# First rows transposed row by row into eight banks, two products ahead of the second half, gate rows taken from x by columns

**Profile.** One profiled execution on the slowest core, in us unless ns is written; L12 is line 12 of the kernel. 1 busy time (PEld: TensorE's weight loads), 2 busy tenths in 40 slices (PEclk: granted clock), 3 DMA queues, 4 the chain that ended last, 5 costly groups with the idle time before them and its releaser, 6 DMA issues.

```text
span 2175.0 us, 37794 instructions; the slowest of 8 cores (2155.6 to 2175.0 us)
## 1 busy us (share of the span) xinstructions
PE 2090.7 (96%) x10418; PEld 1042.8 (48%) x10418; DVE 1707.7 (79%) x1976; ACT 1022.8 (47%) x1533; POOL 1125.4 (52%) x662
## 2 busy tenths in 40 slices
PE   3799999999999999999999999999999999999998
PEld 3345754848574444444444444444444444444443
DVE  6766456464748899988888999898888669999996
ACT  4465323222225555555555555555542036666663
POOL 4456146362605555555555554655553426666665
PEclk9888899999999999999999999999999999999999
DMA  9966368777693465653332332424327753455554
GB/s 258 224 115 133 89 131 156 150 140 162 148 232 124 131 180 130 163 143 110 131 119 107 117 131 93 148 76 131 116 96 234 250 171 101 146 162 178 163 168 194
DMA packets 154455, 323.52 MB, mean 149 GB/s; under 512 B 30736, under 2 KB 96400, under 8 KB 142480
## 3 DMA queue, kind: packets, MB, share of 16 engines
q1 hardware_dynamic: 140048, 287.55, 42.1%
q0 software_dynamic: 14208, 33.56, 11.0%
HBM read 270.72 MB, written 88.08 MB: 165 GB/s over the span
## 4 chain that ended last, share of the span: by engine, by line
PE 77%; DVE 9%; issue 6%; DMA 5%; POOL 1%; SPq 1%; ACT 1%; DVEq 0%; ACTq 0%; POOLq 0%
PE bank L928 28%; PE bank L1046 17%; PE bank L832 10%; PE bank L826 7%; PE bank L998 4%; PE bank L967 4%; PE bank L946 4%; DMA ws<-wip 3%; DVE bank L1367 1%; DVE wsum L1394 1%; PE bank L954 1%; DVE hop L1414 1%; DMA X<-xnt 1%; PE bank L777 1%; DMA xs<-xtp 1%
## 5 line engine op out<-in xcount | busy, mean ns | idle before, releaser
L928 PE MATMUL bank<-X,wsum 128*128 128x512 f16 x2048 | 495.5, 379 | 6.5 <-ACT cb L1747 6.5
L1731 ACT ACTIVATE ebig<-bank,biasc 128x512 bf16<-128x512 f32 x512 | 336.9, 687 | 331.8 <-PE bank L946 322.7
L1046 PE MATMUL bank<-hb,dw 128*128 128x512 bf16 x1792 | 388.0, 379 | 0.9 <-ACT da L1794 0.6
L928 PE MATMUL bank<-X,raw 128*128 128x512 f16 x1536 | 373.9, 379 | 7.4 <-DVE cb L1405 3.5
L928 PEld LDWEIGHTS bank<-X,wsum 128*128 128x128 f16 x2048 | 199.9, 98 | 256.5 <-issue 21.3
L832 PE MATMUL bank<-X,ws 128*128 128x512 f16 x1344 | 320.3, 394 | 2.1 <-DVE ws L1158 1.0
L1962 POOL TENSOR_TENSOR tsum<-tsum,ebig 128x2048 f32<-128x2048 f32 x64 | 270.3, 4223 | 81.8 <-ACT ebig L1731 81.8
L1046 PEld LDWEIGHTS bank<-hb,dw 128*128 128x128 f16 x1792 | 174.7, 98 | 213.9 <-issue 5.2
L928 PEld LDWEIGHTS bank<-X,raw 128*128 128x128 f16 x1536 | 149.5, 98 | 195.9 <-issue 21.0
L832 PEld LDWEIGHTS bank<-X,ws 128*128 128x128 f16 x1344 | 134.1, 101 | 167.1 <-issue 43.9
L826 PE MATMUL bank<-ws,X 128*128 128x256 f16 x1792 | 209.9, 280 | 0.4 <-DVE ot L1236 0.3
(11 more groups left out here) (136 smaller groups left out, 2988.1 us busy)
## 6 DMA issues: line engine op xcount, KB each, us to landing
raw<-guq SPq DMA_DIRECT2D x64, 1024.0 KB, 6.8
dw<-dwq SPq DMA_DIRECT2D x64, 512.0 KB, 5.2
hops<-hop SPq DMA_DIRECT2D x32, 896.0 KB, 3.9
hb<-hops SPq DMA_DIRECT2D x56, 512.0 KB, 8.0
ws<-wip POOLq DMA_DIRECT2D x96, 256.0 KB, 10.0
xt<-xb SPq DMA_DIRECT2D x16, 1024.0 KB, 16.7
vd<-ot SPq DMA_DIRECT2D x64, 128.0 KB, 4.7
xs<-xtp SPq DMA_DIRECT2D x32, 256.0 KB, 3.7
```

Source lines behind the costliest of these rows:

```text
L928: mm = e.matmul((two if k in (2, 7, 4) else one)[:, :], src[:, o + c * 128:o + c * 128 + 128], self.xop[GOP[k]][:, c * 512:c * 512 + 512], ...
L1046: mm = e.matmul((two if k in (2, 7, 4) else one)[:, :], self.dw[m % 8][:, o + c * 128:o + c * 128 + 128], self.hb[r % 2][k][:, c * 512:c * ...
L1731: e.activation(self.ebig[:, kb * 512:kb * 512 + 512], self.psc[n % 2][:, :], AF.Exp, bias=self.biasc[:, c:c + 1], scale=SCALE).then_inc(se ...
```

**Timings so far.**

| what | value |
|---|---|
| time, median of 3 runs (lowest to highest) | 2180.11 us (2178.2 to 2180.49) |
| the profiled execution: time, span of its slowest core | 2176.63 us, 2175.0 us |
| spans of the eight cores | 2155.6 to 2175.0 us |
| granted TensorE clock, mean, cores 0 to 7 | 0.99, 0.991, 0.979, 0.979, 0.992, 0.991, 0.989, 0.992 |
| busy: TensorE, VectorE, ScalarE, GpSimd | 2090.7, 1707.7, 1022.8, 1125.4 us |
| chain of work that ended last: TensorE, VectorE, no visible wait, DMA | 77%, 9%, 6%, 5% |

**Task.**

```python
xn  = layernorm(x)
xa  = layernorm(xn) * ln_w + ln_b                 # second norm, inside attention
q, k, v = split(xa @ W_in)                        # 16 heads of 128, D = 2048
q, k = rope(q), rope(k)                           # first 64 channels, interleaved pairs
attn = softmax(q k^T / sqrt(128)) v @ W_out + xn
ffn  = (silu(xn @ Wg^T) * (xn @ Wu^T)) @ Wd^T     # I = 8192, weights dequantised
out  = x + attn + ffn
```

**Modification.** Tiles 0 to 3 are transposed singly, each as soon as it is scaled, into eight banks (eight column blocks each); chunks 8 to 15 follow as before, also over eight banks. The identity matrix is loaded behind the first tile, with a semaphore of its own. Chunks 16 to 31 come in one piece before unit 4, behind the first two products (units 0 to 3). VectorE, not GpSimd, makes the weight sums of the first two parts; GpSimd scales tiles 4 to 7. The spilled rows, their transposing reads, and the waits on them are gone: `rest_vector` now makes the normalised rows in a tile `xn` from `xtp` (x by columns), ScalarE writes its f16 copy, GpSimd adds it to x. Rows 8 to 15 are loaded later (`BLOCK1`), and their statistics and transposes move with them. The product with the cosines is made in place in `rraw`, behind the product that turns it on TensorE.

```diff
+BLOCK1 = {(0, 10): (8, 9), (0, 12): (10, 11), (1, 4): (12,), (1, 8): (13,), (1, 12): (14,), (3, 2): (15,)}
...
 def first_sync(self, e):
-        for t in range(4):
+        self.load_x(e, 0)
+        e.dma_start(out=self.idf[:, :], in_=self.d["idf"][:, :]).then_inc(self.s_idf, 16)
+        for t in range(1, 4):
             self.load_x(e, t)
...
-        for t in range(4):
-            e.wait_ge(self.s_xn, t + 1)
-            self.spill_x(e, t, t)
-        e.wait_ge(self.s_tr, 16)
-        for t in (8, 9, 10, 11):
-            self.load_x(e, t)
...
 def proj_sync(self, e):
+                if (s, x) in BLOCK1:
+                    for t in BLOCK1[s, x]:
+                        if t == 8:
+                            e.wait_ge(self.s_tr, 32)
+                            e.wait_ge(*self.loaded(3, 2))
+                        if t == 15:
+                            e.wait_ge(self.s_tr, 48)
+                        self.load_x(e, t)
...
 def tensor(self, e):
-                if s == 0 and x < 4:
-                    if x == 0:
-                        e.wait_ge(self.s_xra, 4)
-                        e.wait_ge(self.s_xrp, 4)
-                    for n in range(16 + 4 * x, 20 + 4 * x):
+                if s == 0 and x == 4:
+                    e.wait_ge(self.s_xrp, 6)
+                    for n in range(16, 32):
                         self.chunk_tensor(e, n)
...
 def first_tensor(self, e):
-        e.wait_ge(self.s_const[0], 48)
-        e.wait_ge(self.s_xra, 2)
-        e.wait_ge(self.s_xrp, 2)
-        for n in range(16):
+        e.wait_ge(self.s_idf, 16)
+        for t in range(4):
+            e.wait_ge(self.s_xrp if t % 2 else self.s_xra, t // 2 + 1)
+            for c in range(8):
+                m = e.transpose(self.bank[c][:, t * 128:(t + 1) * 128], self.xt[t][:, c * 128:(c + 1) * 128],
+                                self.idf[:, :])
+                if t == 3:
+                    m.then_inc(self.s_tr, 1)
+        for n in range(8, 16):
             self.chunk_tensor(e, n)
...
+    def first_weights(self, e, p):                          # VectorE, p = 0, 1
+        w = lambda i: self.wpos(p, i)[:, :]
+        e.wait_ge(*self.loaded(p, 0))
+        e.wait_ge(*self.loaded(p, 2))
+        e.tensor_sub(w(7), w(1), w(5)).then_inc(self.s_S[7], 1)
+        e.wait_ge(*self.loaded(p, 3))
+        e.wait_ge(self.s_S[7], p + 1)
+        e.tensor_add(w(5), w(5), w(4)).then_inc(self.s_S[5], 1)
+        self.sum_weights(e, p, 6)
...
 def keep_scalar(self, e, s, what, g):
-        elif g == 0:
-            e.wait_ge(self.s_xd[0], 32)
...
 def first_pool(self, e):
-        for t in range(3):
-            self.back_pool(e, t)
-        self.row_pool(e, 5)
-        self.back_pool(e, 3)
-        self.row_pool(e, 7)
-        for p in range(2):
-            self.sum_pool(e, p, 7)
-            self.sum_pool(e, p, 5)
+        for t in range(4, 8):
+            self.row_pool(e, t)
         for b in range(4):
             self.load_w(e, 2, b)
...
 def turn_pool(self, e, s, r):
-        if n >= 2:
-            e.wait_ge(self.s_ro, n - 1)
-        e.tensor_mul(self.ra[n % 2][:, :], self.rraw[g][:, :], self.cos[:, o:o + 512]).then_inc(self.s_ra, 1)
+        e.wait_ge(self.s_tu, n + 1)
+        e.tensor_mul(self.rraw[g][:, :], self.rraw[g][:, :], self.cos[:, o:o + 512]).then_inc(self.s_ra, 1)
```

More of the change, by code:

```diff
@@ L91, with count_of @@
 AT = [[BEHIND[8 * u + c] for c in range(8) if 8 * u + c in BEHIND] for u in range(448)]
-QSTAT = {u + 4 * i + q: (t0 + i, q) for u, t0, n in ((10, 8, 6), (44, 14, 2)) for i in range(n) for q in range(4)}
+QSTAT = {u + 4 * i + q: (t0 + i, q) for u, t0, n in ((16, 8, 7), (48, 15, 1)) for i in range(n) for q in range(4)}
 SCALE_AT = {u + 2: t for u, (t, q) in QSTAT.items() if q == 3}
+BLOCK1 = {(0, 10): (8, 9), (0, 12): (10, 11), (1, 4): (12,), (1, 8): (13,), (1, 12): (14,), (3, 2): (15,)}
 LATE_T = {}
 for _i in range(8):
[L98 to L104, removed]
+    for _u, _n in ((36, 32), (56, 48)):
+        LATE_T[(_u + _i) // 14, (_u + _i) % 14] = [_n + 2 * _i, _n + 1 + 2 * _i]
 def by_vector(n):
-    return (n + 1) // 2
+    return n % 2 == 1 if n < 16 else n < 32 and n % 4 == 3
+def count_of(n):
+    return len([m for m in range(n + 1) if by_vector(m) == by_vector(n)])
 def chunk_of(n):
@@ L122 @@
 XR = [14 * s + x for s, xs in ((5, (1, 5, 9)), (6, (1, 7)), (7, (1, 7)), (8, (1, 7)), (9, (1, 7)), (10, (1, 7)),
[L123 to L128, removed]
+                               (11, (1, 5, 9)), (12, (7, 11)), (13, (1, 5, 9)), (14, (1, 7)), (15, (1, 5, 9)),
+                               (16, (1, 7)), (17, (1, 5, 9)), (18, (1,))) for x in xs]
+WIDE = {14 * 4 + 8: 0, 14 * 11 + 13: 1}
+XLOAD = {max(u - 12, XR[i - 3] + 7 if i >= 3 else 0, {1: 69, 16: 170}.get(i, 0)): i for i, u in enumerate(XR)}
+XMAKE = {u: i for i, u in enumerate(XR)}
+XADD = {u + 2: i for i, u in enumerate(XR)}
 XSTORE = {u + 3: i for i, u in enumerate(XR)}
-XMAKE = {u: i for i, u in enumerate(XR)}
 XLN = [11, 11, 10, 0]
[L133 to L138, removed]
+XSN = [11, 11, 10, 0]
+ROW_AT = [2, 4, 5, 0, 6, 3, 1, -1, -2, 4, 5, 0, 6, 3, 2, 4]
 class Program:
@@ L167, in __init__ @@
         d["out"] = nc.dram_tensor("out", [D, 1024], F32, kind="ExternalOutput").ap()
-        internal("xns", [1024, D], F16)
         internal("xnt", [128, ND, 1024], F16)
@@ L220, in __init__ @@
         self.sin = at("sin_sb", [128, S], F32, 186112)
-        self.xnr = [at(f"xnr{i}", [128, D], F16, o) for i, o in enumerate(
-            (202496, 206592, 218880, 222976, 194304, 198400))]
+        self.xs = [at(f"xs{i}", [128, 512], F32, o) for i, o in enumerate((194304, 196352, 220928))]
+        self.xn = at("xn", [128, 512], F32, 198400)
+        self.tb = [at(f"tb{i}", [128, 512], F16, 200448 + 1024 * i) for i in range(2)]
         self.bt = [[at(f"bt{j}{i}", [128, 128], F32, o + 512 * i) for i in range(4)]
                    for j, o in enumerate((196352, 198400))]
-        self.tb = [at(f"tb{i}", [128, 512], F16, 200448 + 1024 * i) for i in range(2)]
         self.pa = [at(f"pa{i}", [128, 512], F32, 202496 + 2048 * i) for i in range(2)]
@@ L229, in __init__ @@
         self.rraw = [at(f"rraw{i}", [128, 512], F16, 218880 + 1024 * i) for i in range(2)]
-        self.ra = [at(f"ra{i}", [128, 512], F16, 220928 + 1024 * i) for i in range(2)]
         self.rs = at("rs", [128, 512], F32, 222976)
@@ L233, in __init__ @@
         self.sqb = [at(f"sqb{i}", [128, 512], BF16, 227072 + 1024 * i) for i in range(2)]
-        self.xs = [at(f"xs{i}", [128, 512], F32, o) for i, o in enumerate((194304, 196352, 198400))]
-        self.xt = [at(f"xt{t}", [128, D], F32, 210688 if w is None else x1[w]) for t, w in enumerate(ROW_AT)]
+        self.xt = [at(f"xt{t}", [128, D], F32, {-1: 210688, -2: 194304}.get(w) or x1[w]) for t, w in enumerate(ROW_AT)]
         self.xop = self.X[1]
@@ L285, in __init__ @@
         self.s_const = [sem(f"s_const{i}") for i in range(3)]
+        self.s_idf = sem("s_idf")
         self.s_vconst = sem("s_vconst")
@@ L302, in __init__ @@
         self.s_tv = sem("s_tv")
-        self.s_xn = sem("s_xn")
-        self.s_xna = sem("s_xna")
-        self.s_xd = [sem(f"s_xd{i}") for i in range(5)]
+        self.s_xa = sem("s_xa")
+        self.s_xh = sem("s_xh")
+        self.s_xt = [sem(f"s_xt{i}") for i in range(2)]
         self.s_t = {k: sem(f"s_t{k}") for k in (5, 6, 7, 4)}
@@ L505, in pass_x @@
             i = XSTORE[u]
-            e.wait_ge(self.s_xm, i + 1)
-            e.dma_start(out=self.d["xres"][i % 16, :, i // 16 * 512:i // 16 * 512 + 512], in_=self.xs[i % 3][:, :]
-                        ).then_inc(self.s_xo[i % 3], 16)
+            c, o = i % 16, i // 16 * 512
+            e.wait_ge(self.s_xh, i + 1)
+            e.dma_start(out=self.d["xnt"][:, c, o:o + 512], in_=self.tb[i % 2][:, :]).then_inc(self.s_xt[i % 2], 16)
+            e.wait_ge(self.s_xa, i + 1)
+            e.dma_start(out=self.d["xres"][c, :, o:o + 512], in_=self.xs[i % 3][:, :]).then_inc(self.s_xo[i % 3], 16)
         if u in XLOAD:
@@ L512, in pass_x @@
                 e.wait_ge(self.s_xo[i % 3], 16 * (i // 3))
-            if i in (1, 2, 16, 17):
-                e.wait_ge(self.s_bT, 2 * (i // 16) + 2)
+            if i in (1, 16):
+                e.wait_ge(self.s_bT, 2 * (i // 16) + 1)
             e.dma_start(out=self.xs[i % 3][:, :], in_=self.d["xtp"][i % 16, :, i // 16 * 512:i // 16 * 512 + 512]
                         ).then_inc(self.s_xl[i % 3], 16)
[L518 to L536, removed]
     def store_o(self, e, s, t, g):
@@ L558, in load_rows @@
         if i == 0:
-            e.wait_ge(self.s_xo[3], 512)
+            for z in range(2):
+                e.wait_ge(self.s_xt[z], 128)
+        if i == 3:
+            for z in range(2):
+                e.wait_ge(self.s_xt[z], 256)
         e.dma_start(out=self.xop[GOP[k]][:, :].rearrange("p (c t) -> p c t", c=8),
@@ L638, in load_xt @@
         if i == 0:
-            for z in range(4):
+            for z in range(3):
```

(172 more changed lines are left out.)

16 lines of the change are left out of this document (removed).

**Effect.** Change in run time: +0.85%.

The change made the kernel slower: 2200.76 us, median of 3 runs (2198.2 to 2202.2), against 2180.11 before, a ratio of 1.0085 with a 95% interval of 1.0046 to 1.0125. Measured again on another chip, the ratio was 1.0059 (1.0041 to 1.0077). The forecast was 2166 us.

The account below looks back on a forecast made before the run. TensorE was taken to bound the kernel as a whole, but its idle time at the start to be what the change could win: 15 us gained less 1 us for rows loaded later, from 2180.11 to 2166 us, range 2151 to 2178.

Parts of the forecast that it names:

- The start gains 15 us, and the lead survives.: Kernel start: third product at about 57 us instead of 72.0, 15 us gained; later weights land earlier, so the lead survives.
- Only the start has much to give, and later stages are off the path.: TensorE idles about 43 us in the first 78, 10 us in the next 112; later DMA savings are off the path.
- The cosine product behind the turn costs nothing much, since VectorE has slack.: Rope steps: 1.6 us of TensorE in each of 16 would lose 26 us (2192 us); VectorE's slack hides most; slower 0.08.
- 1 us for rows loaded later.: Rows 8 to 15, loaded later after the change: 1 us taken off the gain.
- The granted clock, which the range was widened for: Low clock of 0.84 in the second window may lengthen or shorten with the new start; only widens the range.

**Why the prediction was wrong.**

The main cause: the change won 16.7 us by the end of projection step 5 and lost 30.0 us in steps 6 to 19, for the most part by two new waits in TensorE's queue (21.1 us came back with both undone). The first is the cosine product made in place, which must wait for the turn on TensorE and so delays the GpSimd work queued behind it. The second is a gate row put ahead of the turn's product with the sines in VectorE's queue, in steps 13 and 17, where its load of x lands late. With the cosine product freed from the turn alone, steps 6 to 19 took 372.8 us instead of 388.6; with the rows of the two steps moved behind the turn alone (units 1, 7 and 10) 375.8; with both 367.5; before the change 358.6. All step times here are those of cores at full granted clock.

- *The start gains 15 us, and the lead survives.* Half right. 16.7 us of lead were there at the end of step 5, but that the size held is luck, for it did not come where the sum put it. The third product was forecast at 57 us and came at 63 to 67, so step 0 ended only 5.5 us earlier (89.3 against 94.8 us). The weights of part 2 were issued near 45 us instead of 57, as forecast, but GpSimd's first sum of them began at 73 to 76 us instead of 78 to 82. The other 11.2 us came in steps 1 to 5, to which the prediction gave nothing: there waits of 10.6 us of the sum-of-squares product for VectorE were gone on the core looked at, and the granted clock stayed at 1.00 where it had fallen to 0.87 to 0.91; which part of the change did this was not tried. The step that failed at the start was to count the faster weight sums on VectorE as pure gain: VectorE's queue is in order, so while it waited for those weights (3.9 and 3.5 us idle at 47 and 51 us) it did not empty the banks of the second half's transposes, and TensorE waited 4.5 us for one of them. With those sums moved behind the copies, step 0 ended another 3.7 us earlier.
- *Only the start has much to give, and later stages are off the path.* This was the step that failed for the outcome. The little idle time of the later steps said that they had little to give; it was read as if they had nothing to lose. Before, TensorE waited under 2 us for other engines from 247 to 640 us on such a core; after, 24 us (10.9 for the turn's sine product, 9.4 for sums of squares, 3.8 for weight sums). A stage that runs without idle time has waits that just end in time, and each edit that delays an engine there must be costed.
- *The cosine product behind the turn costs nothing much, since VectorE has slack.* This was named as the strongest way to be slower, with 1.6 us in each of 16 rope steps (the kernel has 12), and put aside. The wrong engine was examined: the wait holds GpSimd, and through its in-order queue the weight sums and the sums of squares behind it. Adding this one wait to the kernel before cost 6.9 us in steps 6 to 19 (ratio 1.0029, interval 1.0002 to 1.0056); removing it from the kernel after gave 15.8 us back.
- *1 us for rows loaded later.* That term was about the second token block. The gate rows, which the change also moved, had no term. Of their now three rows in steps 13 and 17 (before, two) the second stands just ahead of the turn's product with the sines. In step 13 its load was issued at 436.2 us while eight loads of weights were issued from GpSimd's queue between 434 and 438 us, and VectorE could start only at 448.4, though the median time to landing for these loads is 3.8 us. Before the change the load of the same row took as long (12.5 us from issue to use), but the row stood behind the turn, and TensorE did not wait. So the loss is the row's place in the queue, and not a slower load. The Trainium skill ("DMA: Bandwidth & Descriptors", section "Issuing engines are not separate DMA queues") says that transfers issued by different engines share the same 16 DMA engines and interleave; the trace is in line with it, with 12.2 us from issue to first use here.
- *The two losses do not add up.* Taken away singly they give back 15.8 and 12.8 us, together 21.1. With the cosine product freed, TensorE's longest wait for the turn grew from 8.2 to 11.2 us on the same core. The load of x, now issued 4.3 us behind the first weight load instead of 2.1, took 16.0 us instead of 13.7 until its use; that this order is the reason was not tried. With both taken away, 8.9 us against the kernel before remain. On the core looked at they lie in steps 13 and 14, and the longest wait there is again for a load of x (4.1 us of VectorE). On other cores up to 4.2 us lie in step 19 too, for a reason that stays open.

The granted clock, which the range was widened for, did not decide it: on cores at full clock step 19 ends at 637.7 us against 624.4, and in a second profiled execution, in which all cores had a mean clock of at least 0.99, it still ended at 637.5 us.

**What to carry to other kernels.**

Idle time shows what a stage can give, not what it can lose: where a change adds a dependence or moves work in a saturated stage, follow the in-order queue of the engine that now waits and list what stands behind it. Saving a buffer by working in place turns two parallel readers into a sequence; writing the product into the tile that takes the sum needed no more memory and kept them parallel. A load whose lead is fixed in units can come too late in a step that also starts eight weight loads instead of four, so consumers of such loads should not stand ahead of what the bounding engine waits for.

**What the runs showed of the hardware.**

A short wait cost more than its length. After TensorE's idle time of 6.8 us in step 13 the granted clock of the next 8 us was 0.59 on average, so mostly the lower of the engine's two levels (1.2 and 2.4 GHz), and eight matmuls took 3.62 us instead of 1.89; then it was 1.00 again. Windows of the kernel after, core 5 (columns: window, TensorE, weight loads, VectorE, ScalarE, GpSimd, clock, DMA share, GB/s):

```profile
424.00:432.00 8.00, 8.00 (x39) 3.57 (x37) 5.41 (x9) 1.71 (x3) 1.92 (x3) 1.00 0.29 101
432.00:450.00 18.00, 10.57 (x49) 4.42 (x46) 7.42 (x11) 4.98 (x9) 11.05 (x14) 0.90 0.89 162
450.00:458.00 8.00, 7.35 (x21) 2.83 (x22) 5.03 (x5) 1.86 (x4) 6.48 (x4) 0.59 0.60 148
458.00:470.00 12.00, 11.81 (x59) 5.49 (x57) 7.49 (x12) 3.63 (x7) 5.79 (x6) 1.00 0.34 98
```

The Trainium skill ("TensorE: Matmul & The Clock Gate", section "Part 1: The HAM clock gate") says that the clock falls to 1.2 GHz after the array has been idle and rises again with work; the trace agrees, with 0.59 after the 6.8 us gap and 1.00 in the window behind it.

On some cores the granted clock stayed at 0.81 although TensorE was busy throughout (core 2 after the change, 140 to 280 us), while core 5 had 1.00 in the same stretch of the same execution. After the change such cores ended step 5 some 16 to 21 us later than the others. What sets it off was not tried.
